# A graph layer: one more tile of gathered rows goes to SyncE, and columns move from VectorE to ScalarE

**Profile.** The page is one execution under the profiler, slowest core; times in us unless marked ns, Lnnn a source line. Parts: engine busy times, 40 slices in busy tenths (PEclk is TensorE's granted clock), DMA queues, the critical chain, the costliest instruction groups (busy, mean ns, idle before and its releaser), DMA issues.

```text
span 2040.4 us, 40976 instructions
## 1 busy us (share of the span) xinstructions
PE 1481.9 (73%) x7574; PEld 844.8 (41%) x7574; DVE 1574.1 (77%) x9178; ACT 974.5 (48%) x3641; POOL 1470.1 (72%) x1558
## 2 busy tenths in 40 slices
PE   1588887777767766667667667777777777788887
PEld 1245554344434433334334334444444444344444
DVE  7577776787788787788878878878878778887755
ACT  5245553445455455445454545545544545544433
POOL 7777777777777777777777777777777777777502
PEclk6699998989899999999999999889898898989988
DMA  6622225222222222222222222222222222222101
GB/s 191 125 58 59 58 58 55 56 54 53 54 53 53 58 51 55 54 53 53 54 53 53 53 54 58 53 54 53 53 53 52 53 59 48 58 53 63 41 21 43
DMA packets 171954, 118.82 MB, mean 58 GB/s; under 512 B 34531, under 2 KB 145500, under 8 KB 171708
## 3 DMA queue, kind: packets, MB, share of 16 engines
q0 software_dynamic: 48896, 50.12, 13.8%
q1 hardware_dynamic: 122668, 65.87, 12.1%
q10 hardware_dynamic: 144, 0.63, 0.1%
HBM read 106.68 MB, written 6.40 MB: 55 GB/s over the span
## 4 chain that ended last, share of the span: by engine, by line
DVE 43%; issue 18%; POOL 12%; DVEq 12%; PE 11%; ACT 2%; DMA 1%; POOLq 0%; ACTq 0%
DVE xcol L746 13%; POOL hrow L440 12%; DVE onehot L776 8%; DVE bn L721 7%; DVE cen L734 4%; DVE node_in L705 4%; DVEq L743 4%; DVEq L744 3%; DVEq L696 2%; PE l L946 2%; DVEq L776 1%; PE agg L981 1%; DVE st L730 1%; PE l L964 1%; DVE st L727 1%
## 5 line engine op out<-in xcount | busy, mean ns | idle before, releaser
L440 POOL DMA_INDIRECT hrow<-h_tab,src_tab x1488 | 1410.6, 948 | 453.3 <-issue 450.9
L746 DVE COPY xcol<-node_in x2304 | 343.3, 149 | 203.8 <-issue 172.8
L946 PE MATMUL l<-h,w 128*128 128x512 f32 x392 | 237.1, 689 | 293.5 <-ACT h L548 293.4
L776 DVE TENSOR_SCALAR onehot<-iota,dst_tab,rstd 128x64 f32<-128x64 f32 x1564 | 378.7, 337 | 1.4 <-issue 1.3
L531 ACT ACTIVATE h<-l,w 128x512 f32<-128x512 f32 x196 | 134.5, 686 | 442.6 <-PE l L973 388.8
L981 PE MATMUL agg<-onehot,cen 128*64 128x64 f32 x3128 | 224.5, 225 | 118.4 <-DVE onehot L776 118.1
L981 PEld LDWEIGHTS agg<-onehot,cen 128*64 128x64 f32 x3128 | 197.3, 138 | 158.4 <-DVE onehot L776 144.0
L946 PEld LDWEIGHTS l<-h,w 128*128 128x128 f32 x392 | 60.2, 193 | 455.3 <-ACT h L548 452.8
L512 ACT ACTIVATE xcol<-node_in x2304 | 237.9, 185 | 6.2
L964 PE MATMUL l<-xT,w 128*128 128x512 f32 x392 | 237.3, 692 | 0.0
L995 PE MATMUL l<-h,w 128*128 128x512 f32 x392 | 220.9, 646 | 0.1
(11 more groups left out here) (162 smaller groups left out, 1703.1 us busy)
## 6 DMA issues: line engine op xcount, KB each, us to landing
arow<-in_edge_attr_dram SPq DMA_DIRECT2D x195, 256.0 KB
hrow<-h_tab,src_tab POOLq DMA_INDIRECT x1488
node_in<-zeros SPq DMA_DIRECT2D x1, 3328.0 KB, 25.0
xn<-in_x_dram SPq DMA_DIRECT2D x3, 1024.0 KB, 10.3
h_tab<-hn SPq DMA_DIRECT2D x3, 1024.0 KB
out_dram<-hn SPq DMA_DIRECT2D x12, 256.0 KB, 2.1
nat<-in_src_dram SPq DMA_DIRECT2D x1, 768.0 KB
nat<-in_dst_dram SPq DMA_DIRECT2D x1, 768.0 KB
```

What stands on the lines that cost most here:

```text
L440: pool.indirect_dma_start(out=hrow[0:n, g % SLOTS, j, :], out_offset=None, in_=table, in_offset=bass.IndirectOffsetOnAxis(ap=indices(j)[0: ...
L746: last = nc.vector.tensor_copy(xcol[0:H, bass.ds(m, 1), p:p + 1].rearrange("d o p -> d (o p)"), node_in[H:P, bass.ds(col_rows[p - p0], 1)])
L776: last = nc.vector.tensor_scalar(onehot[:, j, q, :], iota[:, :], dst_tab[:, bass.ds(i * CPG - CPG + q // 2, 1), q % 2:q % 2 + 1], rstd[:, ...
L946: pe.matmul(ps_l2[:, 0:m], wl2[:, :], h1[:, 0:m], start=True, stop=True).then_inc(s_l2, 1)
```

**Old kernel.**

| | before |
|---|---|
| time, median of three | 2040.42 us (2039.61 to 2043.11) |
| profiled execution: time, span | 2042.25 us, 2040.4 us |
| GpSimd busy | 1470.1 us (72%), 1528 gathers |
| VectorE busy | 1574.1 us (77%) |
| TensorE busy | 1481.9 us (73%) |
| ScalarE busy | 974.5 us (48%) |
| mean granted TensorE clock | 0.926 |

**Task.**

```python
h = jnp.maximum(_layernorm(x, axis=-1), 0.0)                   # x: 12500 x 64
msg = jnp.concatenate([h[src], edge_attr], axis=1)             # 200000 edges, src random, dst sorted
msg = _mlp(msg, w1_0, b1_0, w1_1, b1_1, w1_2, b1_2, g1, be1, w1_o, b1_o)   # 3 relu layers, layernorm, linear
agg = jax.ops.segment_sum(msg, dst, num_segments=12500)
z = jnp.concatenate([h, agg, u[batch]], axis=1)
out = x + h + _mlp(z, w2_0, b2_0, w2_1, b2_1, w2_2, b2_2, g2, be2, w2_o, b2_o)
```

**Patch.** In 16 groups, two groups (`OWN`, eight apart) leave their last tile out of the gather, and SyncE loads its 128 rows one by one, 16 in a group, at addresses from registers. Two others (`COLG`) leave out their last two tiles; of these four tiles ScalarE copies the columns of three (24 or 28 in each of 15 groups) and VectorE those of one (8 or 12). In 16 groups GpSimd gathers 122 tiles where it gathered 124. `xcol` holds two tiles at fixed places where it held one for each of 18 turns. ScalarE's square root, which VectorE's reciprocal waits for, moves from behind the eviction of `h0` to behind that of `h1`.

```diff
-    COLG = I1 + SLOTS - 1
-    COLUMNS = [(0, 20), (20, 40), (40, 60), (60, 80), (80, 96), (96, 112), (112, 128)]
-    COLS_MOST = 20
+    OWN = I1 + 5
+    EACH = P // SLOTS
+    COLG = [I1 + 10, I1 + 15]
+    STEPS5 = [(0, 28), (28, 56), (56, 80), (80, 104), (104, 128)]
+    LISTS = [(0, 0), (0, 1), (1, 1), (1, 0)]
+    ACT_COLS = [STEPS5[r % 5] + (r // 5,) for r in range(15)]
+    DVE_COLS = [((0, 12) if r == 0 else (12, 24) if r == 1 else (8 * r + 8, 8 * r + 16)) + (3,) for r in range(15)]
+    COLS_MOST = 28
...
-        HANDED[COLG + m * SLOTS] = (TILES - 2, TILES - 1)
+        HANDED[OWN + m * SLOTS] = (TILES - 1,)
+    for m in range(LOOPS):
+        for g in COLG:
+            HANDED[g + m * LOOP] = (TILES - 2, TILES - 1)
...
-                for t in range(2):
-                    sp.dma_start(col_src[t], tile_sources(COLG, t)).then_inc(s_colix, 16)
-            with sp.Fori(33, GROUPS - 2, 2) as g:
-                load_attr(g, 1)
-                load_attr(g + 1, 0)
+                sp.dma_start(own_src, tile_sources(OWN, 1, SLOTS)).then_inc(s_ownix, 16)
+                for y, (c, t) in enumerate(LISTS):
+                    sp.dma_start(col_src[y], tile_sources(COLG[c], t, LOOP)).then_inc(s_colix, 16)
+            sp.wait_ge(s_ownix, 16)
+            own_regs = [sp.alloc_register(f"own_row{c}") for c in range(EACH)]
+            with sp.Fori(0, LOOPS) as n:
+                for k in range(2):
+                    first = OWN + k * SLOTS
+                    for q in range(SLOTS):
+                        load_attr(n * LOOP + (first - 7 + q), (first - 7 + q) % 2)
+                        if q == 0:
+                            sp.wait_ge(s_tra, n * LOOP + (first - LOOP + 1))
+                        sp.reg_load(own_regs, own_src[0:1, bass.ds(n * 2 + k, 1), q * EACH:(q + 1) * EACH])
+                        own_rows = [sp.snap(r, min_val=0, max_val=N - 1) for r in own_regs]
+                        for e in range(EACH):
+                            p = q * EACH + e
+                            sp.dma_start(own[p:p + 1, k, 1, :], h_tab[bass.ds(own_rows[e], 1), :]).then_inc(s_own[k], 16)
+            for g in range(OWN - 7 + TURNS * SLOTS, GROUPS - 1):
+                load_attr(g, g % 2)
...
-                            act.activation(xcol[H:P, bass.ds(m, 1), p:p + 1].rearrange("d o p -> d (o p)"),
+                            act.activation(xcol[LISTS[y][1] * H:(LISTS[y][1] + 1) * H, x, p:p + 1],
                                            node_in[H:P, bass.ds(col_rows[p - p0], 1)], ACT.Copy)
...
                 if opens:
                     act.wait_ge(s_l0, i + 1)
                     act.activation(h0[:, 0:n], ps_l0[:, 0:n], ACT.Relu, bias=bias1[:, 0:1]).then_inc(s_h0, 1)
-                lo, hi = RAW_T if isinstance(i, int) and i + 1 < RAWS else OUT_T, ALLT if mid else OUT_T
-                act.wait_ge(s_var, i + 2)
-                root_step(P, lo, hi).then_inc(s_root, 1)
...
                 if opens:
                     act.wait_ge(s_l1, i + 1)
                     act.activation(h1[:, 0:n], ps_l1[:, 0:n], ACT.Relu, bias=bias1[:, 1:2]).then_inc(s_h1, 1)
+                lo, hi = RAW_T if isinstance(i, int) and i + 1 < RAWS else OUT_T, ALLT if mid else OUT_T
+                act.wait_ge(s_var, i + 2)
+                root_step(P, lo, hi).then_inc(s_root, 1)
                 columns(1)
...
+                    if p0 == 0:
+                        dve.wait_ge(s_l0, i)
                     for p in range(p0, p1):
-                        last = nc.vector.tensor_copy(xcol[0:H, bass.ds(m, 1), p:p + 1].rearrange("d o p -> d (o p)"),
+                        last = nc.vector.tensor_copy(xcol[0:H, x, p:p + 1],
                                                      node_in[H:P, bass.ds(col_rows[p - p0], 1)])
...
+                    if owned is not None:
+                        m, count = owned
+                        pe.wait_ge(s_own[m], count)
+                        last = pe.transpose(ps_ta[:, (CPG - 1) * P:CPG * P],
+                                            own[:, m, :, :].rearrange("p t d -> p (t d)"), ident[:, :])
```

More of the change, by code:

```diff
@@ L86, in gnn_layer, with columns_of @@
     for m in range(TURNS):
-        HANDED[COLG + m * SLOTS] = (TILES - 2, TILES - 1)
+        HANDED[OWN + m * SLOTS] = (TILES - 1,)
+    for m in range(LOOPS):
+        for g in COLG:
+            HANDED[g + m * LOOP] = (TILES - 2, TILES - 1)
+    def columns_of(steps, n, r):
+        if r < len(steps) and steps[r] is not None:
+            p0, p1, y = steps[r]
+            return p0, p1, n, LISTS[y][0], y
     def taken(g):
@@ L113, in gnn_layer, with source_row @@
         assert TURNS * P <= NBE * HALF * H
-        def source_row(r):
-            return hn[r:r + 1, :, :].rearrange("o a d -> o (a d)")[:, 0:TURNS * P].bitcast(i32).rearrange("o (m p) -> o m p", p=P)
-        col_src = [source_row(0), source_row(64)]
+        def source_row(r, c=0):
+            return hn[r:r + 1, :, :].rearrange("o a d -> o (a d)")[:, c * LOOPS * P:(c * LOOPS + (TURNS if r == 32 else LOOPS)) * P].bitcast(
+                i32).rearrange("o (m p) -> o m p", p=P)
+        own_src = source_row(32)
+        col_src = [source_row(r, c) for r, c in ((0, 0), (0, 1), (64, 0), (64, 1))]
         nat = sb("nat", [P, 2, CBLK, CHUNK], i32)
@@ L128, in gnn_layer @@
         idx = sb("idx", [P, 2, TILES], i32)
-        xcol = sb("xcol", [P, TURNS, P])
+        own = sb("own", [P, 2, 2, H])
+        xcol = sb("xcol", [P, 2, P])
         xT = sb("xT", [P, GROUP])
@@ L194, in gnn_layer @@
         s_hn, s_hnv = sem("s_hn"), sem("s_hnv")
+        s_own, s_ownix = [sem("s_own0"), sem("s_own1")], sem("s_ownix")
         s_colix, s_cold = sem("s_colix"), sem("s_cold")
@@ L253, in tiles, with tile_sources @@
             return t0, t0 + (t1 - t0) * 5 // 8, t1
-        def tile_sources(g, t):
+        def tile_sources(g, t, step):
             e0 = g * GROUP + (CPG - 1) * CHUNK
-            return src[e0:e0 + TURNS * SLOTS * GROUP].rearrange("(o m e) -> o m e", o=1, e=SLOTS * GROUP)[:, :, t:CHUNK:2]
+            return src[e0:e0 + LOOPS * LOOP * GROUP].rearrange("(o m e) -> o m e", o=1, e=step * GROUP)[:, :, t:CHUNK:2]
         block = ctx.enter_context(nc.Block())
@@ L439, in gather @@
                 for j, n in taken(g):
+                    beside_own = j == TILES - 2 and HANDED.get(g) == (TILES - 1,)
+                    to = own[0:n, (g - OWN) // SLOTS % 2, 0, :] if beside_own else hrow[0:n, g % SLOTS, j, :]
                     pool.indirect_dma_start(
-                        out=hrow[0:n, g % SLOTS, j, :], out_offset=None, in_=table,
+                        out=to, out_offset=None, in_=table,
                         in_offset=bass.IndirectOffsetOnAxis(ap=indices(j)[0:n, :], axis=0)).then_inc(s_hg[g % SLOTS], 16)
@@ L508, in columns @@
                     if cols is not None:
-                        p0, p1, m = cols
+                        p0, p1, m, x, y = cols
                         half = (p1 - p0) // 2
                         for p in range(p0 + c * half, p0 + (c + 1) * half):
-                            act.activation(xcol[H:P, bass.ds(m, 1), p:p + 1].rearrange("d o p -> d (o p)"),
+                            act.activation(xcol[LISTS[y][1] * H:(LISTS[y][1] + 1) * H, x, p:p + 1],
                                            node_in[H:P, bass.ds(col_rows[p - p0], 1)], ACT.Copy)
@@ L525, in edge_iter @@
                 if cols is not None:
-                    p0, p1, m = cols
-                    act.reg_load(col_regs[0:p1 - p0], col_src[1][:, bass.ds(m, 1), p0:p1])
+                    p0, p1, m, x, y = cols
+                    act.reg_load(col_regs[0:p1 - p0], col_src[y][:, bass.ds(m, 1), p0:p1])
                     col_rows = [act.snap(r, min_val=0, max_val=N - 1) for r in col_regs[0:p1 - p0]]
@@ L567, in _ @@
             act.activation(flag[0:1, 0:1], ps_agg[H:H + 1, 0:1], ACT.Copy).then_inc(s_flag, 1)
-            act.wait_ge(s_colix, 32)
+            act.wait_ge(s_colix, 16 * len(LISTS))
             with act.Fori(0, LOOPS) as n:
@@ L571, in _ @@
                     edge_iter(n * LOOP + (I1 + r), (I1 + r) % 2, True, True, None, True,
-                              COLUMNS[r % SLOTS] + (n * 2 + r // SLOTS,) if r % SLOTS < len(COLUMNS) else None, r % SLOTS == SLOTS - 1)
+                              columns_of(ACT_COLS, n, r), I1 + r in COLG)
             act.wait_ge(s_flag, 1)
@@ L741, in edge_iter @@
                 if cols is not None:
-                    p0, p1, m = cols
-                    dve.reg_load(col_regs[0:p1 - p0], col_src[0][:, bass.ds(m, 1), p0:p1])
+                    p0, p1, m, x, y = cols
+                    dve.reg_load(col_regs[0:p1 - p0], col_src[y][:, bass.ds(m, 1), p0:p1])
                     col_rows = [dve.snap(r, min_val=0, max_val=N - 1) for r in col_regs[0:p1 - p0]]
+                    if p0 == 0:
+                        dve.wait_ge(s_l0, i)
                     for p in range(p0, p1):
```

(22 more changed lines are left out.)

**After the run.** New time over old: 0.9854, so faster.

The changed kernel takes 2011.22 us (median of 4 runs, 2009.65 to 2014.09), the kernel before 2040.45 us beside it: ratio 0.9854, 95% interval 0.9842 to 0.9866. It is faster by 29.2 us. The profiled span fell from 2040.4 to 2012.3 us.

What follows compares the result with a forecast made beforehand. The prediction took GpSimd's gathers, with VectorE at a similar load, to bound the loop. 22.5 us of gathers plus an estimated 12 us of backlog gave 2040 - 34 = 2006 us, between 1993 and 2034 us.

Steps and rivals of the forecast that it cites:

- 22.5 us for 18 gathers fewer on GpSimd: GpSimd's share of the gain: 18 gathers removed at 1.253 us each, 22.5 us off the kernel's time.
- an estimated 12 us of backlog: At the kernel's end: the arithmetic lags about three groups behind the last gather; following more closely saves an estimated 12 us.
- run side by side at nearly one pace: In the loop before: GpSimd's gathers need 9.7 us a group, hardly ever waiting, and VectorE has a similar load.
- faster than GpSimd's 9.55 us a group: In the changed loop: with half of VectorE's copies gone, 1.9 us a group, the arithmetic chain falls below GpSimd's new 9.55 us.
- SyncE's price: 16 row loads a group at 0.25 us, 4 us; with register work an estimated 7 to 8 us, below 9.55.
- The later square root: ScalarE's square root moved later may make VectorE wait about a microsecond, which VectorE then has to spare.

**Why the prediction held in its result and not in all of its steps.**

The time forecast was 2006 us; 2011.2 us was measured, a gain of 29.2 us where 34 were forecast: 22.5 us for 18 gathers fewer on GpSimd, and an estimated 12 us of backlog, by which the arithmetic lagged behind the gathers at the end.

The main cause of the gain: before the change VectorE's single-column copies held the loop at 10.0 us a group, and GpSimd, which needed 9.71, ran ahead of it. The change takes half of these copies away (their cost on VectorE went from 547 to 240 us), and from about 700 us on the arithmetic follows the gathers, at 9.55 us a group in the loop and on to the end, so that the 18 gathers which SyncE's row loads replace shorten the kernel. Both parts are needed. With the gathers left as they were and VectorE relieved the kernel took 2033.45 us, 7.7 us less than before; with the gathers handed to SyncE and VectorE's copies left as they were it took 2048.17 us, 7 us more than before; with both 2011.22 us. The same 18 gathers are worth 22 us on the relieved kernel and nothing on the other. The pace in the loop overstates what VectorE held up: the 16 groups behind the loop, without column copies, caught up with the gathers before (7.56 us a group) and cannot outrun them now (9.84). At the end the arithmetic was late by 11 us only: its last group started 20.0 us after the last gather, against 8.9 us now.

The step that does not hold is the first, that in the loop the two engines "run side by side at nearly one pace", 9.7 us a group, read from GpSimd hardly ever waiting. But TensorE did not wait for the gathers in the loop either: there are eight slots between them, and in such a case neither engine's idle time tells the pace. The spacing of the evictions does, and it was 9.99 us. The forecast still came out, because its sum was drawn from the state after, in which the gathers do bind (TensorE's transposes wait 196 us, 164 of them for gathered rows), and because its backlog stood for what VectorE held up. The step that the arithmetic would then be faster than GpSimd's 9.55 us a group held: from 404.3 to 688.0 us, while it caught up, it did 32 groups at 8.9 us each. That the backlog's size came so near is in part luck: no row gave the 12 us.

The two terms of the sum: 22.5 us for 18 gathers were 17.9 us in the start of the last gather, because the remaining gathers lay 1.256 us apart instead of 1.253, which over 1470 of them is about 4.7 us. The backlog, an estimated 12 us, was 10.2 us: from the last gather to the end 109.2 us instead of 119.4.

SyncE's price was taken too low but cost little in the end. A row with its address from a register took 0.41 us and not the 0.25 us of a load with a fixed address; with registers and the attribute load a group takes SyncE 8.9 us at full speed, where 7 to 8 were estimated and 9.55 were to be had. Between 400 and 700 us, while the arithmetic caught up with the gathers, SyncE never waited and TensorE waited 14.8 us for attributes, so there its work did hold the groups up; later the gathers are slower than it. The Trainium skill's page "DMA: Bandwidth & Descriptors", in its section "Issuing engine by pattern", gives indirect loads to GpSimd. The trace agrees with that choice as far as speed goes: GpSimd gives out 128 rows in 1.256 us, while SyncE needs 128 x 0.41 = 52 us for as many. The row loads still pay, because SyncE had waited for 1698 of the 2040 us before, and GpSimd was the next limit.

ScalarE took 1152 more copies (345.9 us busy instead of 237.9) without becoming the limit. The Trainium skill's page "Perfetto Trace Analysis", in its section "Optimizing Scalar/DVE Operations", says that work may go to ScalarE where VectorE is saturated; the 7.7 us of the run with the gathers left as they were agree with it.

The later square root was forecast to make VectorE wait a microsecond that it could spare. It waited 310.5 us in all, and it brought nothing: ahead of the loop it cost 17.9 us (the loop's first group at 404.3 us instead of 386.4), most of which the end hides, where the gathers set the time. With the root back at its old place the changed kernel took 2005.7 us, ratio 0.9829 (0.9812 to 0.9845) against 0.9854 (0.9842 to 0.9866), and on the kernel with the row loads that kept VectorE's copies the later root cost 34.7 us more. With the early root the gathers lay 1.251 us apart and with the late one 1.256; the median gather took 944 ns and 947, which is 4.4 us in all, and does so already ahead of the first group, where the two kernels do the same. Whether the root causes the rest stays open: it is one profile each.

**What to carry to other kernels.**

Where two engines are joined by a deep ring, an engine that never waits is not yet the limit: compare its need in a unit of work with the spacing of an event that occurs once in each unit, here 9.71 against 9.99 us. Such a pace is not yet the gain: ask how late the slower engine still is at the end, behind stretches in which it catches up. Here 0.3 us a group over 144 groups had shrunk to 11 us, relieving VectorE alone brought 7.7 us, and relieving GpSimd alone, which ran ahead, brought nothing; count the two together and ask which third engine is next. An instruction that another engine waits for should not be moved behind work that it doesn't need, unless the trace shows what the move frees.

**What the runs showed of the hardware that was not expected.**

A 256-byte load with its address from a register occupied SyncE for 0.41 us, a fixed one 0.25 us; loading 16 row numbers into registers took about 1.8 us more, from the end of an attribute load to the first row. ScalarE issued single-column copies at addresses from registers every 0.10 us though one lasts 185 ns; VectorE with 149 ns each needed 0.13 to 0.16 us and up to 1.4 us of register work ahead of a set. SyncE's issue of lists of single values is dear: two lists took 13.75 us in the kernel with the row loads alone, behind another such list, and 3.77 us in the kernel before. The median gather took 947 ns in one profiled execution and 944 in another already where the two kernels do the same, which over 1470 gathers makes 4.4 us.
